# Adding routed expert rows to the output in two column halves, in a fused layer on eight cores

**Trace summary.** The page is one execution under the profiler, slowest core; times in us unless marked ns, Lnnn a source line. Parts: engine busy times, 40 slices in busy tenths (PEclk is TensorE's granted clock), DMA queues, the critical chain, the costliest instruction groups (busy, mean ns, idle before and its releaser), DMA issues.

```text
span 3678.2 us, 47293 instructions; the slowest of 8 cores (3646.5 to 3678.2 us)
## 1 busy us (share of the span) xinstructions
PE 3585.8 (97%) x18266; PEld 1675.0 (46%) x18266; DVE 978.1 (27%) x1800; ACT 554.6 (15%) x774; POOL 542.2 (15%) x731
## 2 busy tenths in 40 slices
PE   5999999999999999999999999999999999999998
PEld 3444444444444444444444444444444444444444
DVE  6755555555310332210100110010011111111111
ACT  4422222222100121000000000000001111111111
POOL 3200000000000111001101000000003333333332
PEclk9999999999999999999999999999999999999999
DMA  8299777999577788599999999578966868677473
GB/s 239 49 136 133 108 110 108 133 145 140 144 182 204 226 245 74 85 116 108 117 117 113 139 154 144 161 186 202 219 177 195 276 134 274 137 221 188 82 201 63
DMA packets 170113, 568.61 MB, mean 155 GB/s; under 512 B 47139, under 2 KB 80035, under 8 KB 151971
## 3 DMA queue, kind: packets, MB, share of 16 engines
q0 software_dynamic: 94528, 363.52, 59.6%
q1 hardware_dynamic: 63014, 176.77, 17.1%
q10 hardware_dynamic: 12352, 25.31, 1.8%
HBM read 1027.31 MB, written 205.07 MB: 335 GB/s over the span
## 4 chain that ended last, share of the span: by engine, by line
PE 91%; DMA 6%; DVE 1%; issue 1%; POOL 0%; ACT 0%; DVEq 0%; SPq 0%; POOLq 0%; ACTq 0%
PE p L453 12%; PE p L571 12%; PE p L409 12%; PE p L484 12%; PE p L477 12%; PE p L427 12%; PE p L546 11%; PE p L592 7%; DMA out<-ysb,meta 3%; DMA ring<-wi 1%; DMA ach<-ad 1%; DMA dna<-xwb,widx 0%; PE pb L601 0%; PE pb L517 0%; PE pb L522 0%
## 5 line engine op out<-in xcount | busy, mean ns | idle before, releaser
L409 PE MATMUL p<-xT,ring 128*128 128x512 bf16 x2048 | 470.6, 383 | 12.6 <-DMA ring<-wi 9.3
L477 PE MATMUL p<-x2T,ring 128*128 128x512 bf16 x2048 | 466.5, 381 | 0.0
L484 PE MATMUL p<-x2T,ring 128*128 128x512 bf16 x2048 | 462.9, 379 | 1.2 <-DVE ab L765 1.2
L427 PE MATMUL p<-xT,ring 128*128 128x512 bf16 x2048 | 462.8, 379 | 0.0
L453 PE MATMUL p<-wo,hch 128*128 128x512 bf16 x2048 | 444.5, 379 | 2.5 <-ACT sga L946 1.7
L546 PE MATMUL p<-wd,ach 128*128 128x512 bf16 x2048 | 442.7, 379 | 2.8 <-DMA ach<-ad 1.7
L409 PEld LDWEIGHTS p<-xT,ring 128*128 128x128 bf16 x2048 | 201.5, 99 | 258.8 <-issue 24.3
L477 PEld LDWEIGHTS p<-x2T,ring 128*128 128x128 bf16 x2048 | 201.0, 98 | 243.1 <-issue 4.7
L546 PEld LDWEIGHTS p<-wd,ach 128*128 128x128 bf16 x2048 | 200.1, 98 | 244.9 <-issue 4.4
L484 PEld LDWEIGHTS p<-x2T,ring 128*128 128x128 bf16 x2048 | 200.3, 98 | 243.1 <-issue 1.7
L453 PEld LDWEIGHTS p<-wo,hch 128*128 128x128 bf16 x2048 | 199.7, 98 | 241.5 <-issue 3.4
(11 more groups left out here) (145 smaller groups left out, 2128.2 us busy)
## 6 DMA issues: line engine op xcount, KB each, us to landing
xwb<-xw POOLq DMA_DIRECT2D x42, 2048.0 KB
ring<-wi POOLq DMA_DIRECT2D x32, 1024.0 KB, 18.4
hch<-hd SPq DMA_DIRECT2D x16, 2048.0 KB, 11.3
ring<-su POOLq DMA_DIRECT2D x32, 1024.0 KB, 25.4
ach<-ad SPq DMA_DIRECT2D x16, 2048.0 KB, 11.8
xrb<-x SPq DMA_DIRECT2D x48, 512.0 KB, 12.5
xra<-x SPq DMA_DIRECT2D x16, 1024.0 KB, 18.5
hd<-hb SPq DMA_DIRECT2D x64, 256.0 KB, 13.9
```

Of the source, the lines that this page charges most:

```text
L409: ins = t.matmul(p[po][:], w[:, k * 128:(k + 1) * 128], xs(xT, k)[:, c * 512:(c + 1) * 512], start=k == 0, stop=k == KD - 1)
L427: ins = t.matmul(p[po + 1][:], w[:, (KD + k) * 128:(KD + k + 1) * 128], xs(xT, k)[:, c * 512:(c + 1) * 512], start=k == 0, stop=k == KD - 1)
L477: ins = t.matmul(p[po][:], w[:, k * 128:(k + 1) * 128], xs(x2T, k)[:, c * 512:(c + 1) * 512], start=k == 0, stop=k == KD - 1)
L484: ins = t.matmul(p[po + 1][:], w[:, (KD + k) * 128:(KD + k + 1) * 128], xs(x2T, k)[:, c * 512:(c + 1) * 512], start=k == 0, stop=k == KD - 1)
```

**Old kernel.**

- median of 3 runs: 3680.08 us (3679.12 to 3944.07)
- profiled execution: 3679.86 us, span of its slowest core (3) 3678.2 us
- spans of cores 0 to 7: 3654.0, 3646.5, 3659.1, 3678.2, 3657.8, 3648.2, 3670.7, 3675.8 us
- granted clock of cores 0 to 7: 0.995, 0.996, 0.993, 0.993, 0.995, 0.995, 0.992, 0.992
- TensorE busy: 3585.8 us (97%)
- VectorE, ScalarE, GpSimd busy: 978.1, 554.6, 542.2 us
- share of the chain that ended last: TensorE 91%, DMA 6%
- DMA `out<-ysb,meta` in that chain: 3%

**Task.**

```python
# x: (2, 8192, 2048) f32; two sublayers with residuals
x = x + mixer(layernorm(x))
x = x + ffn(layernorm(x))

def mixer(x):                       # D_MODEL 2048, D_INNER 4096
    xi, gate = split(x @ w_in.T)
    xc = causal_depthwise_conv(xi, conv_w, taps=4) + conv_b
    return (silu(xc) * D * silu(gate)) @ w_out.T

def ffn(x):                         # 8 experts, top 2, width 1024; shared width 4096
    probs = softmax(x @ w_gate)
    topk_w, topk_ids = top_k(probs, 2)
    topk_w = topk_w / sum(topk_w)
    routed = sum over the 2 experts e of a token: topk_w[e] * (silu(x @ wg[e]) * (x @ wu[e])) @ w_down[e]
    shared = (silu(x @ sg) * (x @ su)) @ w_sh_down
    return routed + shared
```

**Change tried.**

- A block's result is added by two indirect DMAs, one for columns 0 to 1023 and one for columns 1024 to 2047, each with a semaphore of its own. The first is issued when the first two down products are copied. The copies of the next block wait for the half that they overwrite. The row numbers for halves of rows are made once, in `idy`, which takes the place of `bst`'s memory.
- In the experts' first round, GpSimd asks for pieces 4 and 5 (the down weights) of block 2 in round 1, after block 1's, and no longer in round 0.
- The first four tiles of the output projection and of the shared down product each wait for the bank that they use, where the first tile waited for all.
- Before the shared gate and up products, VectorE and ScalarE copy a transposed tile to `x2T` ahead of a wait for the stores of `x1`, and no longer behind it.

```diff
--- before.py
+++ after.py
@@ -202,6 +202,7 @@
         cb = const("cb_s", [128, NF], F32, 128)
         dd = const("dd_s", [128, NF], F32, 128)
         wg = const("wg_s", [128, KD * NE], BF16, 256)
+        bst_at = ct[0]
         bst = const("bst", [128, 5 * 24], F32, 480)
         mv = const("mv", [128, 9 * 2], F32, 96)
         rst = const("rst", [128, 9], F32, 64)
@@ -213,7 +214,8 @@
         meta = const("meta", [128, NB * 2], I32, 320)
         widx = const("widx", [128, NB + 1], I32, 160)
 
-        idl = const("idl", [128, 2], I32, 32)
+
+        idy = at("idy", [128, 2 * NB], I32, bst_at)
 
         sgr = [at("sgr0", [128, 512], BF16, RC + 256), const("sgr1", [128, 512], BF16, KB)]
 
@@ -297,7 +299,7 @@
         p_y = sem("pe_expert_down")
         v_y = sem("dve_y_out")
         a_y = sem("act_y_out")
-        s_y = sem("y_added")
+        s_y = [sem("y_half%d_added" % i) for i in range(2)]
         block = ctx.enter_context(nc.Block())
 
 
@@ -444,9 +446,8 @@
                         t.wait_ge(s_hc[n % 2], 16 * (n // 2 + 1))
                     for cc in range(2):
                         idx = (q * NT + tt) * 2 + cc
-                        if idx == 0:
-                            t.wait_ge(v_xi, NI)
-                            t.wait_ge(a_sg, NI)
+                        if idx < 4:
+                            t.wait_ge(a_sg if idx % 2 else v_xi, NI - 1 + idx // 2)
                         if idx >= 4:
                             t.wait_ge(v_b, idx - 3)
                         for f in range(NF):
@@ -537,9 +538,8 @@
                         tx(0)
                     for cc in range(2):
                         idx = (q * NT + tt) * 2 + cc
-                        if idx == 0:
-                            t.wait_ge(a_us, NI)
-                            t.wait_ge(v_u, NI)
+                        if idx < 4:
+                            t.wait_ge(v_u if idx % 2 else a_us, NI - 1 + idx // 2)
                         if idx >= 4:
                             t.wait_ge(v_dn, idx - 3)
                         for f in range(NF):
@@ -766,9 +766,9 @@
                                 halves(p[2 * (i % 2) + 1]), ALU.mult).then_inc(v_u, 1)
 
 
+            out0_rows(PB0_B + NT - 2, x2T, NT - 2)
             v.wait_ge(s_x1[2], x1_last[2])
             v.wait_ge(a_ln, 2 * NT)
-            out0_rows(PB0_B + NT - 2, x2T, NT - 2)
             up_out(0)
             out0_rows(PB0_B + NT - 1, x2T, NT - 1)
             for i in range(1, 8):
@@ -882,15 +882,15 @@
             def y_out(j, c):
                 v.wait_ge(p_y, 4 * j + c + 1)
                 dst = ysb if j < NB - 1 else ysl
-                if c == 0 and 0 < j < NB - 1:
-                    v.wait_ge(s_y, 16 * j)
+                if 0 < j < NB - 1:
+                    v.wait_ge(s_y[c // 2], 16 * j)
                 v.tensor_copy(dst[:, c * 512:(c + 1) * 512], p[4][:]).then_inc(v_y, 1)
 
             v.wait_ge(s_mt, 16)
 
-            last = 2 * pos[NB - 1][1]
+            mrow = meta[:].rearrange("p (l two) -> p l two", two=2)[:, :, 0]
             for c in range(2):
-                v.tensor_scalar(idl[:, c:c + 1], meta[:, last:last + 1], 2.0, float(c),
+                v.tensor_scalar(idy[:, c * NB:(c + 1) * NB], mrow, 2.0, float(c),
                                 ALU.mult, ALU.add).then_inc(v_li, 1)
             for i in range(4):
                 v.wait_ge(s_o[i], 16 * 8)
@@ -1002,8 +1002,8 @@
                     a.wait_ge(v_u, i - 1)
                 a.activation(sgu[i % 2][:], p[2 * (i % 2)][:], AF.Silu).then_inc(a_us, 1)
 
+            out1_rows(PB1_B + NT - 2, x2T, NT - 2)
             a.wait_ge(s_x1[2], x1_last[2])
-            out1_rows(PB1_B + NT - 2, x2T, NT - 2)
             up_silu(0)
             out1_rows(PB1_B + NT - 1, x2T, NT - 1)
             for i in range(1, 12):
@@ -1034,8 +1034,8 @@
                 if j:
                     for c in (1, 3):
                         a.wait_ge(p_y, 4 * (j - 1) + c + 1)
-                        if c == 1 and j >= 2:
-                            a.wait_ge(s_y, 16 * (j - 1))
+                        if j >= 2:
+                            a.wait_ge(s_y[c // 2], 16 * (j - 1))
                         a.copy(ysb[:, c * 512:(c + 1) * 512], p[5][:]).then_inc(a_y, 1)
             for c in (1, 3):
                 a.wait_ge(p_y, 4 * (NB - 1) + c + 1)
@@ -1188,27 +1188,18 @@
                     xg[j % 2][:], None, x2_h,
                     bass.IndirectOffsetOnAxis(meta[:, 2 * L:2 * L + 1], 0)).then_inc(s_xg[j % 2], 16)
 
-            def add_y(j):
+            def add_y(j, c):
+
                 L = pos[j][1]
-                g.wait_ge(v_y, 2 * (j + 1))
-                g.wait_ge(a_y, 2 * (j + 1))
+                src = ysb if j < NB - 1 else ysl
+                g.wait_ge(v_y, 2 * j + c + 1)
+                g.wait_ge(a_y, 2 * j + c + 1)
                 if j:
-                    g.wait_ge(s_y, 16 * j)
-                g.indirect_dma_start(
-                    out_h, bass.IndirectOffsetOnAxis(meta[:, 2 * L:2 * L + 1], 0), ysb[:], None,
-                    compute_op=ALU.add).then_inc(s_y, 16)
-
-            def add_last(c):
-
-                g.wait_ge(v_li, 2)
-                g.wait_ge(v_y, 2 * (NB - 1) + c + 1)
-                g.wait_ge(a_y, 2 * (NB - 1) + c + 1)
-                if c == 0:
-                    g.wait_ge(s_y, 16 * (NB - 1))
+                    g.wait_ge(s_y[c], 16 * j)
                 g.indirect_dma_start(
                     out_h.rearrange("r (h d) -> (r h) d", h=2),
-                    bass.IndirectOffsetOnAxis(idl[:, c:c + 1], 0),
-                    ysl[:, c * 1024:(c + 1) * 1024], None, compute_op=ALU.add).then_inc(s_y, 16)
+                    bass.IndirectOffsetOnAxis(idy[:, c * NB + L:c * NB + L + 1], 0),
+                    src[:, c * 1024:(c + 1) * 1024], None, compute_op=ALU.add).then_inc(s_y[c], 16)
 
             for k in range(8):
                 g.wait_ge(p_d, 4 * k + 2)
@@ -1230,6 +1221,7 @@
             for i in range(4):
                 g.wait_ge(s_o[i], 16 * 8)
             rows(1)
+            g.wait_ge(v_li, 2)
             for j in range(NB):
                 n = next_in_stream(j)
                 m = next_in_stream(j - 1) if j else None
@@ -1241,20 +1233,25 @@
                         g.wait_ge(p_g, 4 * j + i + 1)
                         piece(n, i)
                 if j:
-                    add_y(j - 1)
+                    add_y(j - 1, 0)
+                    add_y(j - 1, 1)
                 if n is not None:
                     g.wait_ge(p_g, 4 * j + 4)
                     piece(n, 3)
                 if j == 0:
-                    for i in range(1, NPC):
+                    for i in range(1, 4):
                         piece(2, i)
                 if m is not None:
                     for i in range(2):
                         g.wait_ge(p_y, 4 * (j - 1) + 2 * i + 2)
                         piece(m, 4 + i)
-            add_last(0)
-            add_last(1)
-            g.wait_ge(s_y, 16 * (NB + 1))
+                if j == 1:
+                    piece(2, 4)
+                    piece(2, 5)
+            for c in range(2):
+                add_y(NB - 1, c)
+            for c in range(2):
+                g.wait_ge(s_y[c], 16 * NB)
 
 
         @block.sync
@@ -1364,7 +1361,8 @@
                     load_a((u + 3) // 2)
                 if u + 3 < 2 * NT:
                     load_x1(u + 3)
-            s.wait_ge(s_y, 16 * (NB + 1))
+            for c in range(2):
+                s.wait_ge(s_y[c], 16 * NB)
             s.wait_ge(s_z, 16)
 
     return nc
```

**Effect.** New time over old: 0.9942, so faster.

The kernel took 3659.28 us (median; 3653.93 in its fastest run), against 3680 us before. The ratio is 0.9942, 95% interval 0.9918 to 0.9965: about 21 us less. Measured again in a later session, it was 0.9944 (0.9924 to 0.9964).

The account below looks back on a forecast made before the run. The prediction took TensorE to bound the kernel, busy for 3585.8 of 3678.2 us. On core 3 it summed 12 + 4.4 + 3.4 + 1 + 3 = 24 us off 3680, so 3656 us, range 3646 to 3668 us.

Parts of the forecast that it names:

- Bound by TensorE, only waits can be won: Whole kernel: TensorE is busy 3585.8 of 3678.2 us, so the change wins only from its short waits and the end.
- Of the 15.0 us that TensorE waited for the result buffer on core 3, 12 would go: Expert stage, core 3: with the add in halves, 12 of 15.0 us in six waits for the result buffer go.
- Of the 24.6 us on core 7, 20 would go: Expert stage, core 7: 20 of 24.6 us in five waits for the result buffer go; core 7 falls below core 3.
- The 4.4 us wait for the third block's down weights would go: Expert stage: the third block's down pieces no longer queue ahead of the second's, so the 4.4 us wait goes.
- The 3.4 us at the transposed tile: Copy to x2T before the shared gate and up products: no longer behind a store, so the 3.4 us wait goes.
- About 1 us for the first tiles of two stages: Output projection and shared down product: first tiles each wait for their own bank, which gives about 1 us.
- 3 us at the end: Kernel end: the last add, held up by the whole add before, goes out some 3 us sooner with halves.
- The feared outcome: Add queue: halves cost about a whole add, ten waits grow 4.3 us each, about 3712 us; no separate chance given.

**Which steps of the prediction failed, and why its sum came near.**

The forecast was 3656 us, range 3646 to 3668, 0.65% less than before. Measured: 3659.28 us, ratio 0.9942, 0.58% less. That the sum came near is luck in part: terms that were too large met terms that were missing, and it was worked out on a core that does not set the time. The step that failed is the one on core 7, that 20 of its 24.6 us of waiting for the result buffer go: 10.8 and, in a second trace, 6.3 us went.

The main cause of the measured win is the split of the add of a block's result into two halves of columns. With the halves alone the kernel took 3665.05 us beside 3676.39 (ratio 0.9968, 12 us less). TensorE's waits for the result buffer went from 65.9 us, summed over eight cores, to 23.0. The second cause is the later request for the third block's down weights: alone it gave ratio 0.9978, 8 us less. The product, 0.9946, is the whole change measured beside the kernel before (0.9944). The two intervals, 7 to 16 us and 4 to 12 us, overlap.

**Bound by TensorE, only waits can be won: held.** TensorE's busy time on core 7 was 3584.6 us before and 3585.0 after. On core 3 it fell from 3585.8 to 3579.3, of which 3.0 us are in the input projection, a stage whose products the change does not touch.

**Of the 15.0 us that TensorE waited for the result buffer on core 3, 12 would go: held, and too low.** 14.7 us went, 14.5 in a second trace.

**Of the 24.6 us on core 7, 20 would go, so that core 7 falls below core 3: failed.** Only 10.8 us went, and 6.3 in a second trace of the same kernel. The step took it that a half, issued sooner and with half the bytes, lands that much sooner. At the two long waits the DMA engines were full (shares of 1.06 and 1.02 on core 7), and a half took 27.69 and 24.87 us from issue to landing, where the whole adds had taken 26.80 and 28.15. The weight pieces issued around the first of them took 26.1 to 33.0 us. Counted from the start of the block's down products, the halves landed after 33.1 and 30.2 us in one trace and 35.3 and 32.5 in another, the whole adds after 36.5 and 37.1. With both halves issued 3.4 us later they landed after 33.7 and 31.7 us, so the earlier issue shows no gain there. The reading is that an add behind weight pieces lands when the queue is through with them. The Trainium skill, page "DMA: Bandwidth & Descriptors", section "Two DMAs through the same engine are not ordered", says that within one queue of one DMA engine descriptors start in order but are pipelined. The landings fit that; no run here shows the order itself.

So core 7 sets the time now, 3658.9 us against core 3's 3648.3. It mostly did so before, too: the prediction counted its sum on core 3 because one profile showed that core slowest by 2.4 us, but in 17 later executions of the kernel before, those behind the ratios, core 7 was the slowest in 14; the medians are 3673.1 us for core 7 and 3668.3 for core 3.

**The 4.4 us wait for the third block's down weights would go: the mechanism held, and the term was probably too small.** The wait is gone on all eight cores. The move alone is worth about 8 us, with an interval of 4 to 12 that still holds 4.4. On core 7 the 32 products behind the wait took 8.49 us instead of 7.07, which adds 1.4 us. TensorE also waited 1.2 us for gathered rows just before; whether the weights held these up is open, as this wait was gone on core 7 with the halves alone as well.

**The 3.4 us at the transposed tile, whose copy no longer stands behind a wait for a store: failed.** The wait was 3.3 us after the change. The copy that TensorE waits for follows ScalarE's normalization of the last tile by 0.50 us in both kernels; the wait for the store, ahead of which the copy was moved, was never the last to end. The row named the copy, not what held the copy.

**About 1 us for the first tiles of two stages, which each wait for their own bank of PSUM: right in kind, too low.** Before, cores 3 and 7 waited 1.7 us for the last ScalarE result ahead of the output projection and 1.0 us for the last VectorE result ahead of the shared down product. Both waits are gone after, 2.7 us. The times can't show so little: halves and weights alone multiply to 0.9946, and the whole is 0.9944 with an interval of 0.0020 to either side.

**3 us at the end, where the last add no longer waits for the whole add of the block before: held.** From the start of the last down products to the end core 3 needs 3.1 us less and core 7 4.5 us less.

**The feared outcome, a half costing the queue as much as a whole one so that everything comes late, did not come.** Its premise is true of one add alone: near the end of core 3 GpSimd waited for a half and went on 9.1 us after its issue, and for a whole add 9.5 us. But two halves are under way together (the second is issued 3.5 us behind the first), and the waits for gathered rows did not grow: summed over the cores they were 29.0 us before, 24.9 with the halves alone, and 13.0 and 16.2 in two traces of the whole change. (The 11 us that this outcome counted as won elsewhere are 11.8 by the prediction's own terms.)

In the profiled executions core 7 fell by 16.9 us. Won: 10.8 (buffer), 4.4 + 1.4 + 1.2 (down weights, the slow products behind them, the gather), 4.5 (end), 2.7 (banks), together 25.0 us. Given back in that execution: 3.9 us of idle time with no shown releaser in the shared gate product, and 3.0 us more waiting for input weights in the first stage, neither of which the change touches. That leaves 18.1, with 1.2 us unaccounted for.

**What to carry to other kernels.**

Before counting on an earlier or smaller transfer, look at what stands ahead of it in its queue: here it removed the waits that were only just too long, but of 22.7 us in two waits behind a full queue 13.8 and 18.3 us stayed in two traces. When a row says that an engine waited for a copy, look up what the copy itself waited for before moving it. Take the core that will set the time from several runs, and work out the sum on every core whose waits differ.

**What the runs showed of the hardware that was not expected.**

A long wait cost TensorE more than its idle time, because its clock fell during it. Stretches of core 7, kernel after, around the first long wait (stretch, us, busy time and instructions of each engine, granted clock, DMA share, GB/s):

```profile
2950.00:2957.00 7.00, 7.00 (x47) 3.64 (x45) 1.35 (x2) 1.61 (x2) 1.00 (x2) 1.00 0.93 382
2958.00:2965.00 7.00, 0.00 (x0) 0.00 (x0) 0.00 (x0) 0.00 (x0) 0.00 (x0) 0.74 1.06 286
2966.00:2969.00 3.00, 2.88 (x7) 1.05 (x8) 0.00 (x0) 0.00 (x0) 1.62 (x1) 0.50 1.06 355
...
2972.00:2975.00 3.00, 3.00 (x21) 1.62 (x20) 0.69 (x1) 0.59 (x1) 1.01 (x1) 1.00 1.00 421
```

TensorE had run at 2.4 GHz, stood idle for 8.31 us, and worked on at 0.50, which is 1.2 GHz. Its 16 products behind the wait:

```profile
2966.11 6.28 PE L592 MATMUL p<-dna,actT 128*128 128x512 bf16 x16 [8.31 <-DVE ysb L887]
```

They took 6.28 us; 16 products at full clock take 3.62 us in the same stage. The length of one wait does not tell it alone. A wait of 0.94 us in the kernel before was followed by 3.61 us, one of 5.50 us in the kernel after by 4.98. On core 3 before, a wait of 2.38 us was followed by 3.61 us, but one of 2.24 us by 5.30; and with both halves issued late one of 1.97 us on core 7 was followed by 5.30. The Trainium skill, page "TensorE: Matmul & The Clock Gate", section "HAM oscillation — how this bites in real kernels", describes matmul tiles that start at the low clock after a wait for a transfer; the trace agrees, with the 0.50 above.

In this change it is why removing the 4.4 us wait for the down weights also removed 1.4 us of slow products on core 7; the granted clock was 0.58 from 2821.5 to 2825 us there. On core 3 of the kernel before there were three such places:

```profile
2827.89 8.63 PE L592 MATMUL p<-dna,actT 128*128 128x512 bf16 x32 [4.36 <-DMA dna<-xwb,widx]
...
2927.04 5.09 PE L592 MATMUL p<-dna,actT 128*128 128x512 bf16 x16 [5.74 <-DVE ysb L887]
...
3110.91 5.30 PE L592 MATMUL p<-dna,actT 128*128 128x512 bf16 x16 [2.24 <-DVE ysb L887]
```

Beside 7.07 us for 32 products and 3.62 for 16 that is 4.7 us of slow products, behind waits that the change removed. It did not win them all: in the kernel after, two waits of core 3 for gathered rows, of 4.98 and 4.17 us, were followed by slow products in turn, and the busy time of its row transposes and down products together fell by only 1.5 us (329.0 to 327.5). So the clock is a small part of why core 3 fell by 29.9 us where 24 were forecast.
